# Value products of two steps issued in one run on TensorE, four places for the exponentials, expert weights loaded into the staging buffers

## The chip, the cores and the metric

The kernel runs on one core of a Trainium2 chip. The metric is device time in microseconds (us), from the start to the end of one execution; of several runs the median is given. Engines are named as the profile names them: PE is TensorE (PEld its weight loads), DVE is VectorE, ACT is ScalarE, POOL is GpSimd, SP is SyncE.

## What is computed

One transformer block on x of shape (8, 512, 256), in float32: cross-attention with 16 heads of 16 numbers each, then a mixture of 8 experts of which each token takes its two best.

```python
xn = layernorm(x)
q, k, v = xn @ wq.T + bq, ctx @ wk.T + bk, ctx @ wv.T + bv        # 16 heads of 16
probs = softmax(einsum('bthd,bshd->bhts', q, k) / 4)
x = x + (einsum('bhts,bshd->bthd', probs, v) as rows of 256) @ wo.T + bo
xf = layernorm(x)
cw = the two largest of softmax(xf @ router_w.T), scaled to sum 1
h = gelu(einsum('td,edh->teh', xf, w1))                            # 8 experts, hidden 1024
x = x + einsum('te,ted->td', cw, einsum('teh,ehd->ted', h, w2))
```

## The kernel before

Every engine has its own program, written out by hand, and semaphores tie them together. Nothing is scheduled by a planner: the order of the work on each engine is the order of the code.

**Attention** goes through 8 batches of 512 tokens, each in 16 steps (`batch`, `STEPS`). Step s is group g = s // 4 of four heads and a quarter kc = s % 4 of the 512 keys. In each step PE issues, for j = 0 to 3, two products of 512 columns in bf16. `score_a` (L1161) makes a tile of scores with queries on the partitions, of the head that is six steps ahead, into one of the two halves of PSUM tile `A`; DVE (`reduce`, L741) takes the maximum of each of its rows. `score_b` (L1170) makes the scores again with keys on the partitions, less that maximum, into one of the two halves of `Bp`; ACT (L625) writes their exponentials to `pT`. A half of `A` is free again when DVE has reduced it, so `score_a` of place k waits for the reduction of place k-2 (`S["red"]`); `score_b` waits in the same way for ACT's exponential of place k-2 (`S["exp"]`).

`values` (L1182) multiplies the exponentials of one step with the values: four float32 products of 32 rows of output each, one head each, which stand side by side on PE's columns, summed over the four steps of a group in PSUM tile `PV`. It stands in each step after the second pair of scores and after the step's `middle` pieces, and takes the exponentials of the step before. `pT` has two places (`s % 2`), so ACT's first exponential of step s waits for the values of step s-2 (`S["pv"]`). When a group is complete, ACT copies `PV` to `pvs` (`pv_copy`, in steps with s % 4 == 0).

**Other work of a batch** is spread over the steps: `middle(s)` stands between the second pair of scores and `values`, `end(s)` after the fourth pair. On PE these are projections of the next batch (L1080, L1088), transposes (L1067, L1100, L1107, L1123), the output projection (L1116) and the router (L1130). On DVE they are layer norm, residuals (L766), the rests of a split into bf16 parts (L734), the division by the softmax sum (L753, L757) and the routing of the batch before (L777 to L866, steps 11 to 15). On ACT they are copies out of PSUM, parts (L529), the high half of the expert weights (L582) and the issue of the rows of maxima by DMA (`max_rows`, L571).

**Expert weights** are split into two halves of 16 bits during attention: SP loads a part into `wst`, ACT and POOL split it into `wsh`, SP stores `wsh` to `wsp` in HBM (`prep`, `prep_out`, semaphore `S["wprep"]`).

**Experts.** The rows of each expert's tokens are scattered to `rows_d` in HBM by POOL (`scatter`, L426), and DVE makes tables of tiles of 128 rows (`S["tabs"]` is 1 when the counts are there, 2 when the tables are, for which it uses `wst` as room to work in). Then PE, ACT and DVE go through 68 tiles, expert by expert: `up` (L1309), GELU (L686), `down` (L1322), and POOL adds the result to the output by an indirect DMA (L486). SP loads each tile's rows to `xrow` (L312) once all scatters have landed, ACT copies them (`row_copy`), PE transposes them. The weights of an expert are one DMA of 2 MB from `wsp` into `whl[q]`, with q the expert's number modulo 2 (`load_weights`, L464, issued by POOL). In the kernel before, the two `whl` are buffers of their own, and the loads for experts 0 and 1 are issued one behind the other, ahead of the last batch's rows and scatter:

```python
load_weights(0, 0)
load_weights(1, 1)
rows(B - 1, False)
scatter(B - 1)
wait(pool, S["wprep"], 32 * E)
wait(pool, S["tabs"], 1)
wait(pool, S["x1_st"], 16 * B)
```

Of the kernel before, what the change touches and what calls it, by code (L numbers as in the profile page):

```python
# [24 lines left out]
P = 128  # L25
# [19 lines left out]
STEPS = 16  # L45
LEAD = 6
EPS = 1e-5
MAXT = 2 * N // P + E
# [3 lines left out]
def build(nc, x, ctxT, wqT, wkT, wvT, woT, bq, bk, bv, bo, rwT, w1, w2, out):  # L52
# [4 lines left out]
    with ExitStack() as ctx:  # L57
# [37 lines left out]
        vaug = sb("vaug", [P, 4, TT, 4, 32])  # L95
        pT = sb("pT", [P, 2, 4, T])
        pvs = sb("pvs", [P, T])
# [29 lines left out]
        wsh = sb("wsh", [P, 8 * HID], F16)  # L127
        whl = [sb(f"whl{q}", [P, 8 * HID], F16) for q in range(2)]

# [209 lines left out]
        def _(pool):  # L339
# [123 lines left out]
            def load_weights(e, q):  # L463
                pool.dma_start(whl[q][:], wsp[bass.ds(e, 1)].rearrange("a p n -> p (a n)")).then_inc(wld[q], 16)  # L464

            load_weights(0, 0)
            load_weights(1, 1)
            rows(B - 1, False)
            scatter(B - 1)


            wait(pool, S["wprep"], 32 * E)
            wait(pool, S["tabs"], 1)
            wait(pool, S["x1_st"], 16 * B)
# [24 lines left out]
        def _(act):  # L499
# [84 lines left out]
            def batch(b, first, last):  # L584
# [34 lines left out]
                for s in range(STEPS):  # L619
                    for j in range(4):  # L620
                        k = (16 * b + s) * 4 + j
                        act.wait_ge(S["b_done"], k + 1)
                        if j == 0 and not (first and s < 2):
                            act.wait_ge(S["pv"], 16 * b + s - 1)
                        nc.scalar.activation(pT[:, s % 2, j, :], Bp[:, j % 2, :], ACT.Exp).then_inc(S["exp"], 1)  # L625
                        if j == 1:
                            middle(s)
                        if s % 4 == 0 and j == 2 and not (first and s == 0):
                            pv_copy(4 * b + s // 4 - 1, first=(first and s == 4))
                    end(s)  # L630
# [427 lines left out]
        def _(pe):  # L1058
# [114 lines left out]
            def values(b, s, first):  # L1173
# [7 lines left out]
                for j in range(4):  # L1181
                    i_ = mm(PV[32 * j:32 * j + 32, :], vaug[:, g, kc, j, :], pT[:, s % 2, j, :],  # L1182
                            start=(kc == 0), stop=(kc == 3))
                i_.then_inc(S["pv"], 1)

            def batch(b, first, last):
# [55 lines left out]
                for s in range(STEPS):  # L1242
                    for j in range(4):
# [3 lines left out]
                        if j == 1:  # L1247
                            middle(s)
                            if not (first and s == 0):
                                values(b, s - 1, first)  # L1250
# [26 lines left out]
            batch(B - 1, False, True)  # L1277
            t = B - 1
            values(B, -1, False)
            pvt_piece(4 * B - 1, (S["attn_g"], 4 * B - 1))  # L1280
# [113 lines left out]
```

## Time and profile before

| | |
|---|---|
| Median of 3 runs | 1090.58 us (1089.99 to 1093.83) |
| The profiled execution | 1088.61 us, its span 1087.0 us |
| Attention (8 batches of 16 steps) | 50.32 to 631.74 us of the span |
| Tail of the last batch, routing, scatter | 631.74 to 678 us |
| 68 tiles of the experts | 678 us to the end |
| PE busy, mean granted clock | 964.6 us (89%), 0.958 of full speed |
| DVE, ACT, POOL busy | 729.7 (67%), 505.2 (46%), 420.6 us (39%) |

A row of the timeline reads: start, duration, engine, line of the code, instruction, tile written and tiles read, shapes, count. Where a row stands for several instructions its duration is from the first one's start to the last one's end. A bracket gives the idle time of the engine ahead of it and the work that ended it. PE's products overlap: one of 512 columns in bf16 shows as 0.38 us but the next starts 0.22 us after it.

### The profile page before, as it was taken

The numbers are of one execution on the slowest core, as the hardware profiler recorded it, in microseconds if no ns is written. First come the engines' busy times: TensorE is split into PE (matmuls) and PEld (weight loads), VectorE is DVE, ScalarE is ACT, GpSimd is POOL, SyncE is SP. The second block draws the span as 40 slices with busy tenths as digits, with TensorE's granted clock in tenths as the row PEclk, the third lists the DMA queues.
The fourth block names the chain that finished last, engine by engine and source line by source line (L and its number), as shares of the span: only waits on it lengthen the run. The fifth ranks groups of instructions, "written<-read, shape, count | busy, mean of one in ns | idle before, by whom it ended". The sixth has DMA issues, their size and how long they took to land.

```text
span 1087.0 us, 24522 instructions
## 1 busy us (share of the span) xinstructions
PE 964.6 (89%) x8084; PEld 587.1 (54%) x8085; DVE 729.7 (67%) x1726; ACT 505.2 (46%) x965; POOL 420.6 (39%) x417
## 2 busy tenths in 40 slices
PE   5699998998999989989989751999998999999995
PEld 2132443433423424433333220898898989898995
DVE  3777788888888888888887645454454545554553
ACT  3267675675675666756756631222222222222221
POOL 5016225644464265256443553122233323332332
PEclk9599999999999999999999885999999999999998
DMA  5846463763764545537636054235434353434332
GB/s 151 192 115 149 145 174 91 232 177 107 212 170 153 170 127 178 169 103 224 168 111 190 40 205 133 41 48 126 117 49 117 48 125 49 116 48 117 47 48 39
DMA packets 118473, 136.43 MB, mean 126 GB/s; under 512 B 30960, under 2 KB 108912, under 8 KB 115344
## 3 DMA queue, kind: packets, MB, share of 16 engines
q1 hardware_dynamic: 100928, 99.62, 33.6%
q0 software_dynamic: 14064, 34.51, 13.7%
q10 hardware_dynamic: 3424, 1.60, 0.6%
q8 instruction: 29, 0.48, 0.2%
q14 instruction: 28, 0.23, 0.1%
HBM read 83.05 MB, written 52.37 MB: 125 GB/s over the span
## 4 chain that ended last, share of the span: by engine, by line
PE 67%; DVE 13%; DMA 10%; ACT 4%; issue 3%; POOL 1%; SPq 1%; POOLq 0%; ACTq 0%; DVEq 0%
PE PV L1322 13%; PE A L1309 13%; PE PV L1182 11%; PE A L1161 9%; PE Bp L1170 7%; DVE mx L741 6%; PE M L1080 4%; DMA meta_in<-rows_d 4%; DMA out_rows<-pvs,meta_id 3%; PE M L1116 3%; PE M L1088 2%; ACT pT L625 2%; PE M L1130 1%; PE M L1100 1%; DMA qst<-mneg 1%
## 5 line engine op out<-in xcount | busy, mean ns | idle before, releaser
L741 DVE TENSOR_REDUCE mx<-A 128x1 f32<-128x512 f32 x512 | 336.3, 685 | 99.3 <-PE A L1161 96.8
L625 ACT ACTIVATE pT<-Bp 128x512 f32<-128x512 f32 x512 | 283.8, 597 | 172.4 <-PE Bp L1170 171.4
L1161 PE MATMUL A<-kst,qst 96*128 96x512 bf16 x512 | 204.7, 401 | 35.5 <-DVE mx L741 23.6
L486 POOL DMA_INDIRECT out_rows<-pvs,meta_id x68 | 112.6, 1656 | 289.6 <-DVE pvs L1044 256.2
L686 ACT ACTIVATE xt<-A 128x512 f32<-128x512 f32 x136 | 81.3, 598 | 266.6 <-DVE xnT L1037 252.3
L1170 PE MATMUL Bp<-qst,kst 98*128 98x512 bf16 x512 | 197.0, 387 | 8.2 <-DMA qst<-mneg 3.5
L1322 PE MATMUL PV<-whl,xnT 128*128 128x256 f16 x1632 | 191.0, 274 | 12.2 <-DVE xnT L1037 12.2
L1309 PE MATMUL A<-xT,whl 128*128 128x128 f16 x3264 | 195.1, 220 | 2.7 <-DVE xT L1027 1.9
L1309 PEld LDWEIGHTS A<-xT,whl 128*128 128x128 f16 x3264 | 189.1, 98 | 5.6 <-issue 3.2
L1161 PEld LDWEIGHTS A<-kst,qst 96*128 96x128 bf16 x512 | 49.8, 97 | 235.6 <-DVE mx L741 176.2
L1322 PEld LDWEIGHTS PV<-whl,xnT 128*128 128x128 f16 x1632 | 157.4, 98 | 31.4 <-DVE xnT L1037 13.6
L1182 PE MATMUL PV<-pT,vaug 128*32 128x512 f32 x1024 | 145.5, 619 | 1.0 <-ACT pT L625 1.0
L1043 DVE COPY meta_id<-meta_in 128x1 uint32<-128x1 uint32 x68 | 10.5, 154 | 182.2 <-DMA out_rows<-pvs,meta_id 88.7
L1037 DVE TENSOR_TENSOR xnT<-xt,xnT 128x512 f16<-128x512 f32 x136 | 94.1, 692 | 4.6
L376 POOL CAST parts<-rest 128x512 bf16<-128x512 f32 x32 | 19.5, 610 | 200.4 <-DVE rest L734 200.4
L1170 PEld LDWEIGHTS Bp<-qst,kst 98*128 98x128 bf16 x512 | 49.8, 98 | 55.5 <-ACT pT L625 17.6
L426 POOL DMA_INDIRECT rows_d<-row,slots_u x64 | 63.1, 986 | 35.0 <-issue 17.7
L400 POOL TENSOR_TENSOR wsh<-wst,wsh 128x512 f16<-128x512 f32 x64 | 74.0, 1157 | 5.3
L1035 DVE CAST xnT<-xt 128x512 f16<-128x512 f32 x136 | 56.9, 419 | 0.0
L387 POOL TENSOR_TENSOR vaug<-vn,bvb 128x256 f32<-128x256 f32 x32 | 22.7, 733 | 87.8 <-ACT vn L501 87.6
L398 POOL TENSOR_SCALAR wst<-wst 128x512 f32<-128x512 f32 x64 | 39.4, 616 | 24.8 <-ACT wsh L582 24.8
L501 ACT ACTIVATE xn<-xrow 128x256 f32<-128x256 f32 x70 | 28.6, 409 | 43.7 <-DMA xrow<-rows_d 43.7
(151 smaller groups left out, 925.5 us busy)
## 6 DMA issues: line engine op xcount, KB each, us to landing
wst<-in_w SPq DMA_DIRECT2D x16, 1024.0 KB, 7.5
wsp<-wsh SPq DMA_DIRECT2D x16, 1024.0 KB, 4.6
whl<-wsp POOLq DMA_DIRECT2D x8, 2048.0 KB, 9.5
xrow<-rows_d SPq DMA_DIRECT2D x71, 128.0 KB, 2.2
scr_k<-parts SPq DMA_DIRECT2D x48, 128.0 KB
kst<-scr_k SPq DMA_DIRECT2D x32, 192.0 KB, 4.0
scr_q<-parts SPq DMA_DIRECT2D x48, 128.0 KB
qst<-scr_q SPq DMA_DIRECT2D x32, 192.0 KB, 3.1
```

What stands on the lines that cost most here:

```text
L400: i_ = nc.gpsimd.tensor_tensor(wsh[:, lo:lo + T], a, wsh[:, hi:hi + T], ALU.subtract)
L426: pool.indirect_dma_start(rows_d, bass.IndirectOffsetOnAxis(slots_u[:, c * TT + tt:c * TT + tt + 1], axis=0), row[:, tt, :], None).then_in ...
L486: pool.indirect_dma_start(out, bass.IndirectOffsetOnAxis(meta_id[:, 0:1], axis=0), ys, None, compute_op=ALU.add).then_inc(S["scat"], 16)
L625: nc.scalar.activation(pT[:, s % 2, j, :], Bp[:, j % 2, :], ACT.Exp).then_inc(S["exp"], 1)
L686: nc.scalar.activation(hf[:, T * k:T * k + T], A[:, k, :], ACT.Gelu, scale=1.0 / WSC).then_inc(S["gelu"], 1)
L741: v.tensor_reduce(mx[:, (h // 4) % 2, h % 4, j:j + 1], A[:, j % 2, :], AX.X, ALU.max).then_inc(S["red"], 1)
L1037: v.tensor_tensor(hl[:, c], hf[:, c], hh[:, c], ALU.subtract).then_inc(S["hl_s"], 1)
L1161: mm(A[:, j % 2, :], qst[0:KS, g, h % 4, P * j:P * j + P], kst[0:KS, g, h % 4, :], start=True, stop=True).then_inc(S["a_done"], 1)
L1170: mm(Bp[:, j % 2, :], kst[0:KM, g, j, P * kc:P * kc + P], qst[0:KM, g, j, :], start=True, stop=True).then_inc(S["b_done"], 1)
L1182: i_ = mm(PV[32 * j:32 * j + 32, :], vaug[:, g, kc, j, :], pT[:, s % 2, j, :], start=(kc == 0), stop=(kc == 3))
L1309: i_ = mm(A[:, k, P * m:P * m + P], whl[q][:, (2 * wp + c) * HID + P * hc:(2 * wp + c) * HID + P * hc + P], xT[:, (2 * xp + c) * P:(2 * xp ...
L1322: i_ = mm(PV[:, 0:D], hp[:, P * hc:P * hc + P], whl[q][:, at:at + D], start=(hc == 0 and z == 0), stop=(hc == HC - 1 and z == 2))
```

## The change

`pT` has four places in place of two. PE issues `values` in even steps alone, for the two steps before it, in one run: eight products and no other between. The first batch has none in step 0, and the tail after the last batch issues the pair of its steps 14 and 15. ACT's first exponential of step s now waits for the values of step s-4.

The two weight buffers of the experts are no longer tiles of their own: `whl[0]` is `wsh`, `whl[1]` is `wst`, read as 16-bit numbers. So the load for expert 0 waits until the last half of the split weights has been stored (`S["wprep"]`), and the load for expert 1 moves behind the last batch's scatter and waits for the tables (`S["tabs"]` 2).

```diff
+PTN = 4
...
-        pT = sb("pT", [P, 2, 4, T])
+        pT = sb("pT", [P, PTN, 4, T])
...
-        whl = [sb(f"whl{q}", [P, 8 * HID], F16) for q in range(2)]
+        whl = [wsh, wst[:].bitcast(F16)]
...
+            wait(pool, S["wprep"], 32 * E)
             load_weights(0, 0)
-            load_weights(1, 1)
             rows(B - 1, False)
             scatter(B - 1)
...
-            wait(pool, S["wprep"], 32 * E)
-            wait(pool, S["tabs"], 1)
+            wait(pool, S["tabs"], 2)
+            load_weights(1, 1)
             wait(pool, S["x1_st"], 16 * B)
...
-                        if j == 0 and not (first and s < 2):
-                            act.wait_ge(S["pv"], 16 * b + s - 1)
-                        nc.scalar.activation(pT[:, s % 2, j, :], Bp[:, j % 2, :], ACT.Exp).then_inc(S["exp"], 1)
+                        if j == 0 and not (first and s < PTN):
+                            act.wait_ge(S["pv"], 16 * b + s - PTN + 1)
+                        nc.scalar.activation(pT[:, s % PTN, j, :], Bp[:, j % 2, :], ACT.Exp).then_inc(S["exp"], 1)
...
-                    i_ = mm(PV[32 * j:32 * j + 32, :], vaug[:, g, kc, j, :], pT[:, s % 2, j, :],
+                    i_ = mm(PV[32 * j:32 * j + 32, :], vaug[:, g, kc, j, :], pT[:, s % PTN, j, :],
                             start=(kc == 0), stop=(kc == 3))
...
-                            if not (first and s == 0):
+                            if s % 2 == 0 and not (first and s == 0):
+                                values(b, s - 2, first)
                                 values(b, s - 1, first)
...
             t = B - 1
+            values(B, -2, False)
             values(B, -1, False)
```

PE's order before, in steps 8 and 9 of a batch, from the value products of step 8 on (`PV` is their sum, `A` and `Bp` the two kinds of scores, `M` a shared PSUM tile):

```order
257 L1182 MATMUL PV<-pT,vaug 32x512 x4
258 L1161 MATMUL A<-kst,qst 128x512
259 L1170 MATMUL Bp<-qst,kst 128x512
260 L1161 MATMUL A<-kst,qst 128x512
261 L1170 MATMUL Bp<-qst,kst 128x512
262 L1161 MATMUL A<-kst,qst 128x512
263 L1170 MATMUL Bp<-qst,kst 128x512
264 L1161 MATMUL A<-kst,qst 128x512
265 L1170 MATMUL Bp<-qst,kst 128x512
266 L1123 MATMUL M<-ident,xn 128x128 x4
267 L1182 MATMUL PV<-pT,vaug 32x512 x4
268 L1161 MATMUL A<-kst,qst 128x512
```

The same place of PE's order in the changed kernel (its lines are one higher):

```order
245 L1183 MATMUL PV<-pT,vaug 32x512 x8
246 L1162 MATMUL A<-kst,qst 128x512
247 L1171 MATMUL Bp<-qst,kst 128x512
248 L1162 MATMUL A<-kst,qst 128x512
249 L1171 MATMUL Bp<-qst,kst 128x512
250 L1162 MATMUL A<-kst,qst 128x512
251 L1171 MATMUL Bp<-qst,kst 128x512
252 L1162 MATMUL A<-kst,qst 128x512
253 L1171 MATMUL Bp<-qst,kst 128x512
254 L1124 MATMUL M<-ident,xn 128x128 x4
255 L1162 MATMUL A<-kst,qst 128x512
256 L1171 MATMUL Bp<-qst,kst 128x512
```

Step 8 has eight value products where it had four, and in step 9 the scores follow the transposes directly.

POOL's order before, from the residual of the last batch to the first look into the table of counts (a bracket names the semaphores waited for):

```order
271 L405 TENSOR_TENSOR xr<-xr,bob 128x1024 [waits s_xr_in]
272 L426 DMA rows_d<-row,slots_u 33792x265 [waits s_xl,s_idw,s_cw_s,s_slot]
273 L426 DMA rows_d<-row,slots_u 33792x265 x7
274 L464 DMA whl<-wsp 128x8192 x2
275 L413 CAST row<-xn 128x4x256 [waits s_sct,s_xn2_s]
276 L415 TENSOR_TENSOR row<-xn,row 128x4x256 [waits s_xh]
277 L416 COPY row<-tok_id 128x4
278 L426 DMA rows_d<-row,slots_u 33792x265 [waits s_xl,s_idw,s_cw_s,s_slot]
279 L426 DMA rows_d<-row,slots_u 33792x265 x7
280 L477 TENSOR_LOAD tab_tiles [waits s_x1_st,s_tabs,s_wprep]
```

The same stretch of POOL's order in the changed kernel:

```order
271 L406 TENSOR_TENSOR xr<-xr,bob 128x1024 [waits s_xr_in]
272 L427 DMA rows_d<-row,slots_u 33792x265 [waits s_xl,s_idw,s_cw_s,s_slot]
273 L427 DMA rows_d<-row,slots_u 33792x265 x7
274 L465 DMA wsh<-wsp 128x8192 [waits s_wprep]
275 L414 CAST row<-xn 128x4x256 [waits s_sct,s_xn2_s]
276 L416 TENSOR_TENSOR row<-xn,row 128x4x256 [waits s_xh]
277 L417 COPY row<-tok_id 128x4
278 L427 DMA rows_d<-row,slots_u 33792x265 [waits s_xl,s_idw,s_cw_s,s_slot]
279 L427 DMA rows_d<-row,slots_u 33792x265 x7
280 L465 DMA wst<-wsp 128x8192 [waits s_tabs]
```

The second load of weights has moved from ahead of the last eight scatters to behind them.

## Rows read from the trace of the kernel before

**Rows 1.** The page: busy time of the engines, and the chain that ended last.

```profile
PE 964.6 (89%) x8084; PEld 587.1 (54%) x8085; DVE 729.7 (67%) x1726; ACT 505.2 (46%) x965; POOL 420.6 (39%) x417
PE 67%; DVE 13%; DMA 10%; ACT 4%; issue 3%; POOL 1%; SPq 1%; POOLq 0%; ACTq 0%; DVEq 0%
```

**Rows 2.** Windows, one batch each: busy time of each engine, granted clock, DMA.

```profile
core 0: us, PE busy (x) PEld busy (x) DVE busy (x) ACT busy (x) POOL busy (x), PEclk, DMA share, GB/s
339.48:415.29 75.81, 70.92 (x366) 28.52 (x364) 63.87 (x153) 48.86 (x95) 37.10 (x40) 0.98 0.56 161
415.29:489.45 74.16, 69.34 (x365) 27.98 (x364) 63.80 (x153) 48.85 (x95) 37.04 (x40) 1.00 0.57 165
```

**Rows 3.** Timeline of PE, steps 8 and 9 of the fifth batch.

```profile
378.37 0.38 PE L1170 MATMUL Bp<-qst,kst 98*128 98x512 bf16 x1
378.68 1.06 PE L1182 MATMUL PV<-pT,vaug 128*32 128x512 f32 x8
379.68 0.39 PE L1161 MATMUL A<-kst,qst 96*128 96x512 bf16 x1
...
384.16 0.38 PE L1161 MATMUL A<-kst,qst 96*128 96x512 bf16 x1
384.38 0.38 PE L1170 MATMUL Bp<-qst,kst 98*128 98x512 bf16 x1
384.60 0.60 PE L1123 MATMUL M<-ident,xn 128*128 128x128 f32 x4
```

**Rows 4.** Timeline of DVE, step 9 of that batch.

```profile
382.57 0.68 DVE L741 TENSOR_REDUCE mx<-A 128x1 f32<-128x512 f32 x1
```

**Rows 5.** Timeline of ACT, step 9.

```profile
383.25 0.63 ACT L501 ACTIVATE xn2T<-M 128x512 f32<-128x512 f32 x1
```

**Rows 6.** Timelines of DVE and PE, step 3.

```profile
352.82 0.68 DVE L741 TENSOR_REDUCE mx<-A 128x1 f32<-128x512 f32 x1
354.13 0.38 PE L1161 MATMUL A<-kst,qst 96*128 96x512 bf16 x1
```

**Rows 7.** Timelines of ACT, DVE and PE, step 7.

```profile
373.34 1.17 ACTq L571 DMA_DIRECT2D qst<-mneg  x2
374.61 1.08 ACT L625 ACTIVATE pT<-Bp 128x512 f32<-128x512 f32 x2 [0.59 <-PE Bp L1170]
374.82 1.40 DVE L741 TENSOR_REDUCE mx<-A 128x1 f32<-128x512 f32 x2
375.55 0.39 PE L1161 MATMUL A<-kst,qst 96*128 96x512 bf16 x1
```

**Rows 8.** Timelines of DVE and PE, step 11.

```profile
391.71 0.68 DVE L741 TENSOR_REDUCE mx<-A 128x1 f32<-128x512 f32 x1
393.43 0.69 DVE L741 TENSOR_REDUCE mx<-A 128x1 f32<-128x512 f32 x1 [0.33 <-PE A L1161]
393.45 0.38 PE L1161 MATMUL A<-kst,qst 96*128 96x512 bf16 x1
```

**Rows 9.** Timelines of DVE and PE, step 13.

```profile
401.11 0.68 DVE L741 TENSOR_REDUCE mx<-A 128x1 f32<-128x512 f32 x1
401.84 0.39 PE L1161 MATMUL A<-kst,qst 96*128 96x512 bf16 x1 [0.24 <-DVE mx L741]
```

**Rows 10.** Windows of 4 us around step 14 of the fifth and the sixth batch.

```profile
404.00:408.00 4.00, 3.98 (x17) 1.50 (x18) 2.48 (x9) 1.02 (x2) 0.00 (x0) 0.57 0.02 4
478.00:482.00 4.00, 3.02 (x19) 1.07 (x19) 3.90 (x14) 1.79 (x3) 0.14 (x1) 1.00 0.01 2
```

**Rows 11.** Start of the experts: timeline of POOL, chain of waits, first row load.

```profile
672.26 0.97 POOL L426 DMA_INDIRECT rows_d<-row,slots_u  x1 [0.30 <-issue]
675.89 2.08 DMA xrow<-rows_d
```

**Rows 12.** DMA issues of 739 to 741 us: KB each, us to landing.

```profile
whl<-wsp POOLq DMA_DIRECT2D x1, 2048.0 KB, 9.6
xrow<-rows_d SPq DMA_DIRECT2D x1, 128.0 KB, 9.0
```

## The prediction

> **What bounds the kernel now.** The page first: PE is busy 89% of the span and makes up 67% of the chain that ended last, DVE 13% [rows 1]. That average mixes attention and experts, so next come the windows of one batch each: of 74.16 us PE is busy 69.34, DVE 63.80, ACT 48.85 [rows 2]. PE's figure counts the overlapped ends of products, and DVE is busy 86% of the time. Two engines near their limit, tied by only two halves of `A`, cannot drift apart: whenever PE does something else for longer than DVE's backlog of two reductions lasts, DVE idles, and the reductions it then owes hold PE. So the timeline has to be read step by step. In attention it repeats: of the six middle batches three take 74.2 us or less, three 75.8 to 75.9.
>
> The rule that PE obeys can be read from step 13: DVE's reduction starts at 401.11, PE waits, and the score product two places on starts at 401.84 [rows 9]. So a `score_a` can start **0.73 us after the start of the reduction two places back**. Likewise a `score_b` starts no earlier than 0.65 us after the exponential two places back (estimated from ACT's 0.60 us and the same hand-over).
>
> **What a pair costs in an even step.** Last product before the values 378.37, values 378.68 (eight records, since each float32 product runs in two passes), next score 379.68 [rows 3]: 1.31 us, less the 0.22 us that the product before takes (384.16 to 384.38 [rows 3]) is 1.09 us for one value block. Inside it the second pass starts about 0.45 us after the first: the block shows as 1.06 us, its last pass 0.59 of that, 0.02 goes to the stagger of the four. A second block directly behind therefore adds two passes, **0.91 us**, and 0.18 us are saved each time, the cost of going into and out of the products of 32 columns. The bounds are 0.85 us (no gap at all) and 1.09 us (nothing saved). There are 7 + 7 x 8 + 1 = 64 pairs.
>
> The Trainium skill (TensorEngine Tiling (Array Packing), Key Properties) says that changing the tiling mode drains TensorE, while going from tile to tile does not. By that rule alone the change would gain at every pair; the row above shows a drain of that kind, and its size, 0.18 us.
>
> **What the odd step gives back.** Taking the block out of an odd step lets the two scores behind it start earlier, unless they would wait anyway. For each odd step I compare the start of the last `score_a` with the start of the reduction two places back plus 0.73 us; the difference is what the odd step can give.
>
> - Step 3: 354.13 - 352.82 - 0.73 = 0.58 [rows 6]. DVE did a rest (L734) between two reductions, so it is late. The same two rows of steps 1, 5 and 15 lie 1.16, 1.23 and 1.28 us apart: 0.43, 0.50, 0.55.
> - Step 9: 384.16 - 382.57 - 0.73 = 0.86 [rows 3, 4], but the transposes behind the scores need ACT's copy, which starts at 383.25 and takes 0.63 [rows 5], so they move from 384.60 [rows 3] to about 383.95: 0.65.
> - Step 7: 375.55 - 374.82 - 0.73 = 0 [rows 7]. ACT is late too: it issues the rows of maxima until 374.51, its first exponential of the step starts at 374.61, and the third `score_b` could not start before 375.26. The value block filled this wait.
> - Step 11: 393.45 - 391.71 - 0.73 = 1.01, but DVE only idled 0.33 ahead of the next reduction [rows 8], and from there to step 14 DVE is what is waited for (routing). 0.33.
> - Step 13: the reduction ends PE's wait although a value block stands ahead of it [rows 9]: 0.
>
> Together 0.43 + 0.58 + 0.50 + 0 + 0.65 + 0.33 + 0 + 0.55 = 3.04 us a batch. After a pair of blocks both helpers have caught up, as they have after one, so nothing else comes back. Eight pairs cost 8 x 0.91 = 7.28. **Net +4.2 us a batch**, six batches **+25.4**. Ends: without the corrections of steps 9 and 11 the gain is 3.93, net +3.35; if nothing came back +7.28.
>
> The first batch has seven pairs and no routing or rest of an earlier batch; the last has no `score_a` after step 9, and there ACT's pace covers what moves. A step with no other work on DVE comes out even. For both with the tail I take +3 us (ends 0 and +8.4, a middle batch's price). **Attention +28.4 us.**
>
> What else moves there costs nothing: ACT's wait for a free place of `pT` is for values of four steps back, which are issued at the latest in step s-2 and so are long done. `PV` is complete in the same steps as before (4, 8, 12, 0), so ACT's copy, POOL's `vaug` and the transposes of `pvs` stay where they are.
>
> **Expert weights.** Load 0 keeps its place on POOL; its new wait is for stores that ACT and POOL finished feeding by step 10, so 0. If they came late there would still be the whole tail, some 38 us from its issue at about 642 us to expert 0's first product at about 680. Load 1 goes behind the last scatter, issued at 672.26 [rows 11], so at about 673.5; its wait for the tables ends while the scatters are being issued. SP is waiting for the scatters to land and issues the first row load at 675.89; it takes 2.08 us, and everything stands behind it [rows 11]. Now 2 MB are under way beside it. The nearest rows: with a weight load of 9.6 us just issued, a row load of the same 128 KB took 9.0 [rows 12], that is, it landed with the weights. So it would land near 683.2 in place of 678.0: **+5.2 us**. Ends: 0 (not disturbed) and +9. Expert 1 needs its weights some 50 us later, so they are no wait.
>
> The Trainium skill (DMA: Bandwidth & Descriptors, Queues, rings and completion order) says that each DMA engine takes turns between its queues packet by packet. By that a row load that shares evenly would take at most twice 2.08 us, and this term would be +2.1; the 9.0 us row speaks against an even share.
>
> **Sum.** 28.4 + 5.2 = +33.6 on the profiled execution's 1088.61 us gives 1122.2. The median of the runs lies 2.0 us above that execution: **1124 us**, 3.1% slower. A measurement of this kernel can tell about 0.5% from no change.
>
> **The rivals.**
>
> 1. *PE alone is the bound, and the drains are saved (faster).* For it: 67% of the chain, and 0.18 us at each of 64 pairs. It decides if the score products of odd steps really move up by the full 1.09 us, the point being that DVE's next reduction is not late. Then -11.5 + 5.2 = -6.3: 1084 us. Against it: six of eight odd steps have DVE or ACT late, by the rows above. 0.08.
> 2. *It comes out even.* DVE's lateness in odd steps is partly owed to the value block itself, and a freer order lets it recover more than I read. Attention 0, +5.2: 1096 us, on the border between no change and slower. 0.10.
> 3. *The clock falls more often.* In step 14 of three middle batches the granted clock was at its lower level for part of the time, 0.57 over 4 us against 1.00 [rows 10], and those batches took 1.65 us longer [rows 2]. Ahead of it lies the stretch in which PE waits for DVE. With the values gone from step 13, PE is idle more there. If four more batches fall, 4 x 1.65 us, and seven doubled blocks run at half speed, 7 x 0.91: +13 on my forecast, 1137 us. None falling would give -5. 0.12.
> 4. *The change does not do what it says.* The order of the instructions shows eight value products in a run, so 0.02.
>
> **How the numbers follow.** The forecast has 0.68. Its own bounds: 3.35 to 4.9 us a batch, 0 to 9 us for the row load, -5 for the clock give about 1110 to 1135. The range reaches towards rival 2 and over most of rival 3: 1101 to 1138. Faster by over 0.5%: rival 1 and a little of the rest, 0.08. Within 0.5%: half of rival 2 and rival 4, 0.08. Slower: 0.84.
>
> **What would show it.** Each pair as sixteen records in about 1.97 us, the next score 1.9 us after its start. DVE idle ahead of the reduction behind a pair longer by 0.9 us, in odd steps shorter or gone; middle batches of 78 to 80 us with DVE's busy time unchanged. PE waiting for ACT in step 7. The first row load taking 7 to 8 us. I am wrong if batches take 72 to 74 us (rival 1), if a pair takes 2.2 us, or if the row load lands in 2 to 4 us.

## The result and the profile after

| | before | after |
|---|---|---|
| Median of 4 runs, on the same chip | 1090.6 us | 1128.56 us (1126.43 to 1133.64) |
| Ratio | | 1.0355 (95% interval 1.032 to 1.039) |
| Profiled execution, its span | 1088.61, 1087.0 us | 1126.43, 1124.8 us |
| Attention, first to last `score_b` | 581.4 us | 611.5 us |
| From there to the first `up` product | 48.8 us | 56.2 us |
| 68 tiles of the experts, to the end | 406.4 us | 406.3 us |
| Mean granted clock | 0.958 | 0.944 |

The change makes the kernel 3.5% slower. The prediction was 1124 us, in a range of 1101 to 1138. Of the 37.8 us on the span, 30.1 are in attention, 7.4 in front of the experts.

The page of the changed kernel first, busy times and the chain of waits. The shares of PE and of the DMAs in the chain are down by 3 points each, those of DVE and ACT are up by 3 and 2 [rows 1]:

```profile
PE 982.1 (87%) x8084; PEld 601.3 (53%) x8085; DVE 725.2 (64%) x1726; ACT 505.5 (45%) x965; POOL 421.8 (38%) x417
PE 64%; DVE 16%; DMA 7%; ACT 6%; issue 3%; POOL 1%; SPq 1%; ACTq 1%; POOLq 0%; DVEq 0%
```

Windows of the changed kernel, the fourth to the sixth batch. The fifth and sixth answer to [rows 2]: 79.19 for 75.81 us, 77.94 for 74.16, and DVE has no more to do (63.37, 62.01 us busy):

```profile
277.34:358.33 80.99, 74.24 (x365) 29.99 (x364) 62.87 (x154) 48.85 (x95) 37.12 (x40) 0.94 0.52 151
358.33:437.52 79.19, 71.29 (x365) 29.50 (x364) 63.37 (x154) 48.84 (x95) 37.22 (x40) 0.98 0.54 154
437.52:515.46 77.94, 71.41 (x365) 29.29 (x364) 62.01 (x154) 48.77 (x95) 37.09 (x40) 0.98 0.55 157
```

Timeline of PE in the changed kernel, steps 7 and 8 of the fifth batch:

```profile
394.12 0.38 PE L1171 MATMUL Bp<-qst,kst 98*128 98x512 bf16 x1
394.63 0.39 PE L1162 MATMUL A<-kst,qst 96*128 96x512 bf16 x1
395.59 0.39 PE L1171 MATMUL Bp<-qst,kst 98*128 98x512 bf16 x1 [0.57 <-ACT pT L626]
...
398.70 0.38 PE L1171 MATMUL Bp<-qst,kst 98*128 98x512 bf16 x1
399.01 1.92 PE L1183 MATMUL PV<-pT,vaug 128*32 128x512 f32 x16
400.87 0.39 PE L1162 MATMUL A<-kst,qst 96*128 96x512 bf16 x1
```

The pair takes 1.86 us to the next score, where one block took 1.00 [rows 3]: the second block costs 0.86 us. In step 7, where the block is gone, PE now stands idle for ACT instead.

Timelines of DVE and of ACT at the same place. DVE runs out of work during the pair, 0.93 us; ACT issues the maxima from 393.67 and starts its exponential at 394.94, as before [rows 7]:

```profile
401.30 1.89 DVE L742 TENSOR_REDUCE mx<-A 128x1 f32<-128x512 f32 x3 [0.93 <-PE A L1162]
...
393.67 1.17 ACTq L572 DMA_DIRECT2D qst<-mneg  x2
394.94 1.09 ACT L626 ACTIVATE pT<-Bp 128x512 f32<-128x512 f32 x2 [0.59 <-PE Bp L1171]
```

Windows from the first `score_b` of one step to that of the next, steps 12, 13 and 14 of that batch in the changed kernel, with PE's timeline in step 13:

```profile
415.45:420.69 5.24, 4.04 (x25) 1.03 (x24) 4.42 (x10) 2.07 (x5) 4.99 (x8) 1.00 1.03 225
420.69:425.54 4.85, 2.50 (x9) 0.54 (x8) 4.75 (x12) 2.85 (x6) 2.86 (x3) 1.00 0.00 0
425.54:433.49 7.95, 7.85 (x47) 3.82 (x46) 5.47 (x19) 2.75 (x6) 0.00 (x0) 0.79 0.01 3
...
422.73 0.39 PE L1162 MATMUL A<-kst,qst 96*128 96x512 bf16 x1 [0.78 <-DVE mx L742]
422.95 0.38 PE L1171 MATMUL Bp<-qst,kst 98*128 98x512 bf16 x1
424.54 0.39 PE L1162 MATMUL A<-kst,qst 96*128 96x512 bf16 x1 [1.21 <-DVE mx L742]
```

Step 13 has no values, and PE is busy 2.50 of 4.85 us, waiting for DVE; in step 14 the clock falls, that is, the granted clock goes to its lower level (1.2 in place of 2.4 GHz), and the step runs at that level for part of the time.

The same three windows in the sixth batch, where the fall stands in step 12:

```profile
494.72:501.47 6.75, 5.66 (x25) 1.15 (x23) 4.54 (x10) 1.96 (x5) 6.50 (x9) 0.75 0.77 176
501.47:504.84 3.37, 2.50 (x10) 0.72 (x9) 3.27 (x12) 2.89 (x6) 1.36 (x2) 1.00 0.01 2
504.84:511.42 6.58, 6.34 (x46) 3.31 (x45) 5.37 (x19) 2.73 (x6) 0.00 (x0) 1.00 0.02 5
```

Step 12 is 1.51 us longer than in the fifth batch, but step 13 is 1.48 shorter; DVE is busy 3.27 us there in place of 4.75. (Why is read at pairs_to_10.) Step 14 without a fall takes 6.58 us, against 5.73 in the batches of the kernel before that have none, which is the pair's 0.86.

The chain of waits at the start of the experts, first the landing of the scatters in the kernel before, where the row load took 2.08 us [rows 11], then both in the changed kernel, with the DMA issue there (KB, us to landing):

```profile
672.26 3.43 DMA rows_d<-row,slots_u
...
705.93 4.56 DMA rows_d<-row,slots_u
710.70 5.20 DMA xrow<-rows_d
...
wst<-wsp POOLq DMA_DIRECT2D x1, 2048.0 KB, 8.7
```

POOL issued that load at 706.90, so it landed at about 715.6 by its 8.7 us; the row load landed at 715.90, beside its end.

By step, as the mean of the six middle batches (the second to the seventh), in us (length of a step from its first `score_b` to the next one's; `pairs_only` is the first experiment below):

| step | 0 | 1 | 2 | 3 | 4 | 5 | 6 | 7 | 8 | 9 | 10 | 11 | 12 | 13 | 14 | 15 |
|---|---|---|---|---|---|---|---|---|---|---|---|---|---|---|---|---|
| before | 3.15 | 5.01 | 3.69 | 5.60 | 6.11 | 5.01 | 5.11 | 4.59 | 3.15 | 4.17 | 5.55 | 3.61 | 4.21 | 4.79 | 6.53 | 4.57 |
| after, less before | +0.86 | -0.41 | +0.86 | -0.56 | +0.48 | -0.48 | +0.86 | -0.01 | +0.86 | -0.61 | +0.88 | -0.42 | +1.56 | -0.24 | +1.24 | -0.54 |
| pairs_only, less before | +0.86 | -0.41 | +0.86 | -0.56 | +0.48 | -0.48 | +0.86 | -0.01 | +0.86 | -0.61 | +0.88 | -0.42 | +1.75 | -0.66 | +0.71 | -0.53 |

### The profile page after: what moved, and what is told of

Same layout as the page of the kernel before. It is cut to its first block, busy times and chain, and to the rows that moved or that the text cites. A ratio compares the mean times of both kernels' runs of the same rounds, so it can differ in the third digit from the quotient of the medians.

```text
span 1124.8 us, 24519 instructions
## 1 busy us (share of the span) xinstructions
PE 982.1 (87%) x8084; PEld 601.3 (53%) x8085; DVE 725.2 (64%) x1726; ACT 505.5 (45%) x965; POOL 421.8 (38%) x417
## 4 chain that ended last, share of the span: by engine, by line
PE 64%; DVE 16%; DMA 7%; ACT 6%; issue 3%; POOL 1%; SPq 1%; ACTq 1%; POOLq 0%; DVEq 0%
PE PV L1325 14%; PE A L1312 13%; PE PV L1183 11%; DVE mx L742 9%; PE A L1162 7%; PE Bp L1171 5%; PE M L1081 4%; DMA meta_in<-rows_d 3%; PE M L1117 3%; ACT pT L626 3%; PE M L1089 2%; PE M L1131 1%; DMA out_rows<-pvs,meta_id 1%; PE M L1101 1%; PE M L1300 1%
## 5 line engine op out<-in xcount | busy, mean ns | idle before, releaser
L742 DVE TENSOR_REDUCE mx<-A 128x1 f32<-128x512 f32 x512 | 332.6, 683 | 132.1 <-PE A L1162 130.7
L1183 PE MATMUL PV<-pT,vaug 128*32 128x512 f32 x1024 | 134.0, 620 | 0.0
L1325 PE MATMUL PV<-wst,xnT 128*128 128x256 f16 x816 | 98.0, 278 | 6.7 <-DVE xnT L1038 6.7
L1312 PE MATMUL A<-xT,wsh 128*128 128x128 f16 x1632 | 98.7, 221 | 2.9 <-DVE xT L1028 1.9
L1312 PEld LDWEIGHTS A<-xT,wsh 128*128 128x128 f16 x1632 | 95.5, 99 | 4.8 <-issue 3.4
L1325 PE MATMUL PV<-wsh,xnT 128*128 128x256 f16 x816 | 94.7, 273 | 3.9 <-DVE xnT L1038 3.9
L1312 PE MATMUL A<-xT,wst 128*128 128x128 f16 x1632 | 96.7, 219 | 0.0
L1312 PEld LDWEIGHTS A<-xT,wst 128*128 128x128 f16 x1632 | 93.8, 98 | 1.0 <-issue 0.2
L1325 PEld LDWEIGHTS PV<-wst,xnT 128*128 128x128 f16 x816 | 79.9, 100 | 17.6 <-DVE xnT L1038 7.5
L1325 PEld LDWEIGHTS PV<-wsh,xnT 128*128 128x128 f16 x816 | 78.2, 98 | 13.0 <-DVE xnT L1038 4.4
L427 POOL DMA_INDIRECT rows_d<-row,slots_u x64 | 63.2, 988 | 35.3 <-issue 17.7
```

The source lines that it names most:

```text
L427: pool.indirect_dma_start(rows_d, bass.IndirectOffsetOnAxis(slots_u[:, c * TT + tt:c * TT + tt + 1], axis=0), row[:, tt, :], None).then_in ...
L742: v.tensor_reduce(mx[:, (h // 4) % 2, h % 4, j:j + 1], A[:, j % 2, :], AX.X, ALU.max).then_inc(S["red"], 1)
L1312: i_ = mm(A[:, k, P * m:P * m + P], whl[q][:, (2 * wp + c) * HID + P * hc:(2 * wp + c) * HID + P * hc + P], xT[:, (2 * xp + c) * P:(2 * xp ...
L1325: i_ = mm(PV[:, 0:D], hp[:, P * hc:P * hc + P], whl[q][:, at:at + D], start=(hc == 0 and z == 0), stop=(hc == HC - 1 and z == 2))
```

## The experiments

The theory: in attention a pair costs its second block whole, and the step left without values gives back only what DVE or ACT are not late by; in front of the experts the late load of weights holds the first row load. The rivals: the shared weight buffers do more than that; each pair costs alike, wherever it stands; a long run of values is dear in itself; the clock does it.

"Both loads early" means that `whl[1]` is a buffer of its own again and both loads stand where they stood:

```diff
-        whl = [wsh, wst[:].bitcast(F16)]
+        whl = [wsh, sb("whl1", [P, 8 * HID], F16)]
...
             load_weights(0, 0)
+            load_weights(1, 1)
...
-            wait(pool, S["tabs"], 2)
-            load_weights(1, 1)
+            wait(pool, S["tabs"], 1)
```

### The two halves of the change

**pairs_only**: the changed kernel with both loads early.

> The pairs and the four places alone: the buffer of expert 0 lies on the staging buffer, that of expert 1 is its own again and both loads are issued where they were. My theory (the loss is in attention, the late load adds a few us at the start of the experts): about +33 us on the kernel before, the changed kernel less 4 to 5; the first row load takes 2.1 us. Rival (the shared buffers hurt more than the pairs): +20 us or less.

Measured: 1118.99 us, ratio 1.0301 to the kernel before (1.0238 to 1.0364), on medians +33.2 us. Attention took 610.6 us (+29.1), and its steps are those of the changed kernel but for the ones where the clock fell (12 to 14). The first row load took 2.17 us. So the pairs hold nearly all of the loss.

**weights_only**: shared buffers and the late load, single values, two places.

```diff
-PTN = 4
+PTN = 2
...
-                            if s % 2 == 0 and not (first and s == 0):
-                                values(b, s - 2, first)
+                            if not (first and s == 0):
                                 values(b, s - 1, first)
...
-            values(B, -2, False)
```

> The shared weight buffers and the late load alone, values one step at a time with two places. My theory: +4 to +5 us on the kernel before, all of it between the last scatter and the first row load's landing (row load 5 us in place of 2.1, scatters landing 1 us later); attention unchanged within 1 us. Rival (the DMA engines take turns evenly between the two loads and nothing is lost, the changed kernel's loss there being the clock): +2 us or less.

Measured: 1.0061 (1.0025 to 1.0098), on medians +5.9 us. Attention is the same to 0.1 us in every middle batch. The chain of this run shows the first row load at 6.92 us, in place of 2.08; from the last `score_b` to the first `up` product it is 52.8 us in place of 48.8. The expectation of 4 to 5 us holds for the trace (+4.0), and the runs allow 2.7 to 10.6. The rival that the two loads share evenly falls: a row load would then take at most about 4.2 us.

```profile
671.78 2.58 DMA rows_d<-row,slots_u
674.57 6.92 DMA xrow<-rows_d
```

**late_load**: shared buffers, single values, four places, and POOL waits for the first row load as well.

```diff
             wait(pool, S["tabs"], 2)
+            wait(pool, S["xrow_in"], 16)
             load_weights(1, 1)
```

> Shared weight buffers, values one step at a time, four places, and the load for expert 1 waits also for the first row load to land. My theory: the 4 to 5 us of the late load come back almost whole, since expert 1 needs its weights 50 us later: within 1 us of the kernel before. Against it: the second and third row loads now run beside it, and the first tile's small loads; if those matter it stays at +3 us or more.

Measured: 1.0024 (0.9994 to 1.0055). The row load is back at 2.03 us and the stretch in front of the experts at 48.4 us:

```profile
670.78 2.54 DMA rows_d<-row,slots_u
673.53 2.03 DMA xrow<-rows_d
```

So sharing the buffers is all but free if the load stays clear of the first row load. That the interval's middle is not quite at 1 I can't tell from noise.

PE's order in attention is here that of the kernel before, and yet only one of the six middle batches has a fall of the clock, against three. In the fifth batch, where steps 12 to 14 took 16.30 us before, at a mean clock of 0.90, they took:

```profile
394.20:408.93 14.73, 12.03 (x71) 4.45 (x71) 14.26 (x39) 8.00 (x16) 7.65 (x10) 1.00 0.34 75
```

So the number of falls differs between executions too, and a count from one profiled execution is to be read with care.

**four_places**: four places, single values, both loads early.

> Four places for the exponentials, values one step at a time, both loads early. My theory: no difference (within 1 us), since ACT never waits for values through the two places. Rival (ACT did wait there, and the four places give something that the pairs take away): 3 us or more faster than before.

Measured: 1.0001 (0.9971 to 1.0032). Every middle batch is within 0.12 us of before. The places alone do nothing.

### One pair in a batch

In each of these three runs all values are single but for one pair; both loads early. For step 8:

```diff
-                            if s % 2 == 0 and not (first and s == 0):
-                                values(b, s - 2, first)
+                            if s != 7 and not (first and s == 0):
+                                if s == 8:
+                                    values(b, s - 2, first)
                                 values(b, s - 1, first)
...
-            values(B, -2, False)
```

> One pair in a batch: no values in step 7, two in step 8, all others single; both loads early, four places. My theory (step 7 gives nothing back because ACT is late): 8 x 0.9 = +7 us. Rival (pairs cost alike wherever they stand, 33/64 us each): +4 us. Rival (the pair saves its drain): -1.5 us.

Measured: 1.0028 (0.9997 to 1.0059), +2.9 us on medians, less than the +7 expected. In the trace step 7 keeps its length (-0.01) and step 8 is 0.86 us longer, in every middle batch.

> One pair in a batch: no values in step 9, two in step 10, all others single; both loads early, four places. My theory (step 9 gives back 0.65 of 0.91 us): +1 to +3 us. Rival (pairs cost alike wherever they stand): +4 us. Rival (the pair saves its drain): -1.5 us.

Measured: 0.9993 (0.9954 to 1.0033), +1.6 us on medians. Step 9 is 0.61 us shorter, step 10 0.87 longer.

In both profiled executions steps 12 to 14 ran at the full clock in all six middle batches, where the kernel before had three falls, which made step 14 0.80 us shorter on the mean; with the pair in step 10, step 12 is 0.27 us shorter as well. Whether the other executions had no falls either isn't known: those of pair_at_8 have mean clocks of 0.960 to 0.965, all near the upper end of what the kernel before has (0.952 to 0.964), those of pair_at_10 spread over 0.954 to 0.963. So the ratios alone don't decide between +0.85 and +0.26 us a batch; the steps do: the two pairs don't cost alike, and steps 7 to 10 moved as they do in the run with all pairs.

**pair_at_12**, one pair in step 12, none in step 11.

> One pair in a batch: no values in step 11, two in step 12, all others single; both loads early, four places. The clock fell in steps 12 to 14 of every middle batch where step 12 had a pair and step 13 no values, and in none where steps 11 to 15 had single values. If the pair in step 12 alone does it: step 11 0.4 us shorter, step 12 0.5 to 1 us longer, and a fall in at least five of the six middle batches. If it takes the empty step 13 as well: at most three falls, as in the kernel before. In all 0 to +10 us.

Measured: 1.0109 (1.001 to 1.0208), +15.2 us on medians, above the 0 to 10 expected. Step 11 is 0.42 us shorter, step 12 2.57 longer, and there is a fall of the clock in all six middle batches, five times in step 12. In the one batch with step 12 at the full clock it took 5.50 us, 1.29 more than before; I had expected 0.5 to 1. Windows over steps 12 to 14 of the fifth batch, first of this run, then of the run with pairs in steps 2 to 10 alone:

```profile
400.99:417.52 16.53, 14.53 (x79) 5.10 (x77) 13.49 (x39) 7.55 (x15) 8.12 (x10) 0.90 0.34 81
...
405.19:419.65 14.46, 12.02 (x70) 4.45 (x70) 14.00 (x39) 7.99 (x16) 7.39 (x10) 1.00 0.28 70
```

So in this execution the falls came with the pair in step 12 alone, without an empty step 13 behind it: the first of the two cases that the expectation set out. The sixth batch of the changed kernel says the same, as its fall stands ahead of the empty step. One of the four executions of this run has a mean clock of 0.961 and took 1092.99 us, so it probably had fewer falls.

**pairs_to_10**: pairs in steps 2 to 10, single values from step 11 on and in step 0.

```diff
-                            if s % 2 == 0 and not (first and s == 0):
-                                values(b, s - 2, first)
+                            if (s % 2 == 0 or s > 10) and not (first and s == 0):
+                                if 0 < s < 11:
+                                    values(b, s - 2, first)
                                 values(b, s - 1, first)
...
-            values(B, -2, False)
```

> Pairs in steps 2 to 10 alone (five a batch), single values in steps 11 to 15 and 0; full reductions, both loads early. My theory (each pair costs 0.86 us less what its odd step gives, wherever the others stand): steps 1 to 10 as in the run with all pairs, +1.9 us a middle batch, steps 11 to 15 as in the kernel before except for the clock, together +12 to +16 us. If the clock's falls in steps 12 to 14 come from the pair in step 12 and the empty step 13, there are at most three in the six middle batches, as before. Rival (the falls come from the whole order with pairs): one in every middle batch, and +20 us or more.

Measured: 1.0169 (1.0129 to 1.0209), +19.0 us on medians, above my 12 to 16; attention itself took 594.6 us, +13.1. The profiled execution is 20.2 us longer than that of the kernel before: of the rest 4.2 lie in the experts, where only the place of one weight buffer is another, and 2.3 in front of them. Steps 1 to 10 are those of the run with all pairs within 0.01 us, save step 4: +0.93 for +0.48, since in five of the six middle batches it took 7.2 to 7.3 us in place of 6.6 to 6.8. No middle batch had a fall of the clock in steps 12 to 14, so all these pairs together don't bring the falls.

Step 4 can be read from the traces. Its transposes wait for DVE's layer norm, in front of which stands a chain of four small operations on `nt`. Transposes of step 4 in the fifth batch of before, after and pairs_to_10; then operations of POOL and DVE in after, then in pairs_to_10:

```profile
358.84 0.63 PE L1067 MATMUL M<-ident,xn 128*128 128x128 f32 x4 [1.08 <-DVE xn L726]
377.93 0.63 PE L1068 MATMUL M<-ident,xn 128*128 128x128 f32 x4 [0.57 <-DVE xn L727]
367.25 0.63 PE L1068 MATMUL M<-ident,xn 128*128 128x128 f32 x4 [1.18 <-DVE xn L727]
...
374.97 1.18 POOL L379 TENSOR_TENSOR parts<-rest,parts 128x512 bf16<-128x512 f32 x1
375.16 1.02 DVE L718 TENSOR_SCALAR nt<-nt 128x4 f32<-128x4 f32 x1
...
363.12 0.75 POOL L388 TENSOR_TENSOR vaug<-vn,bvb 128x256 f32<-128x256 f32 x1
363.49 0.41 DVE L712 TENSOR_TENSOR nt<-nt 128x4 f32<-128x4 f32 x1
363.79 0.62 POOL L377 CAST parts<-rest 128x512 bf16<-128x512 f32 x1
363.93 0.51 DVE L716 SCALAR_TENSOR_TENSOR nt<-mv,nt 128x4 f32<-128x4 f32 x1
364.50 1.17 POOL L379 TENSOR_TENSOR parts<-rest,parts 128x512 bf16<-128x512 f32 x1
364.68 1.00 DVE L720 TENSOR_TENSOR nt<-nt 128x4 f32<-128x4 f32 x1
```

Alone such an operation on `nt` takes 0.15 to 0.22 us. Begun while one of POOL's operations is under way it lasts until about 0.05 us behind POOL's end at most, unless its own time is longer. The changed kernel's chain is held so by one of POOL's operations and takes 1.63 us; that of pairs_to_10 is held by all three and takes 2.23; before it was held by two and took 2.00. In the second batch POOL is done earlier, the chain takes 1.0 to 1.1 us in all three runs, and the pair in step 4 costs 0.8 us in both. No run moved POOL's work alone, but the reading holds in each of the six batches of the three traces.

The same is seen in step 13 of the changed kernel, where POOL splits expert weights beside DVE's routing. POOL and DVE in the fifth batch, then in the sixth, where the fall in step 12 had put DVE's part behind most of POOL's:

```profile
422.47 1.16 POOL L401 TENSOR_TENSOR wsh<-wst,wsh 128x512 f16<-128x512 f32 x1
422.59 1.09 DVE L796 TENSOR_TENSOR rt<-rt,sm 128x32 f32<-128x32 f32 x1
...
501.76 1.15 POOL L401 TENSOR_TENSOR wsh<-wst,wsh 128x512 f16<-128x512 f32 x1
502.62 0.35 DVE L796 TENSOR_TENSOR rt<-rt,sm 128x32 f32<-128x32 f32 x1
```

In both DVE's operation ends 0.05 or 0.06 us behind POOL's. This operation and one more (0.73 us against 0.18) make up 1.29 of the 1.48 us by which DVE's busy time in step 13 came down.

### Is it DVE's lateness?

**short_single** and **short_pairs**: both loads early, single values and pairs, with

```diff
-                v.tensor_reduce(mx[:, (h // 4) % 2, h % 4, j:j + 1], A[:, j % 2, :], AX.X, ALU.max).then_inc(S["red"], 1)
+                v.tensor_reduce(mx[:, (h // 4) % 2, h % 4, j:j + 1], A[:, j % 2, 0:T // 2], AX.X, ALU.max).then_inc(S["red"], 1)
```

> Both loads early, values one step at a time, and DVE's reductions look at the first 256 of the 512 columns of each score tile (the maxima are taken over half of the keys). It is the base for the next run. A reduction should take about 0.35 us less the fixed part, against 0.60 from start to start; attention gets shorter by what DVE held it, 10 to 40 us.

> Pairs of values with the same halved reductions (maxima over half of the keys). My theory (pairs cost because DVE runs out of work during a pair and is late after it): with short reductions DVE is late no more, so against the run with halved reductions and single values the pairs cost at most 8 us (ACT's lateness in step 7 remains, 0.9 us a batch), against 33 with full reductions, and may gain. Rival (a long stretch of values is dear in itself, or ACT is what starves): still +25 us or more.

Measured: short_single 1074.96 us (0.985 of before, 0.9778 to 0.9922), short_pairs 1093.98 us (1.0039, 1.0002 to 1.0075). The pairs still cost 19 us on medians; the two intervals together allow about 12 to 29, and the profiled executions lie 25.6 apart. So the 8 us that I had allowed are out, and the rival's 25 can't be told from what was measured. The steps have to decide. By step, short_pairs less short_single: steps 1, 3, 5, 15 now give back 0.90, 0.72, 1.01, 0.84 us, where they gave 0.41, 0.56, 0.48, 0.54, and the pairs of steps 0, 2, 6, 8 and 10 cost 0.86 to 0.88 as before. So in these four DVE's lateness was what kept the gain. Step 7 still gives nothing and step 9 still 0.61: there it isn't DVE. Step 11 got 0.41 us longer, at the full clock, which I haven't taken apart. And steps 12 to 14 together went from 13.70 to 16.12 us, the clock at its lower level for a part in all six batches. Windows over these three steps in the fifth batch, short_single, then short_pairs:

```profile
385.92:399.61 13.69, 12.02 (x69) 4.45 (x70) 12.23 (x39) 7.94 (x16) 7.15 (x10) 1.00 0.29 69
...
399.71:416.77 17.06, 15.39 (x78) 5.91 (x78) 11.16 (x37) 7.44 (x14) 6.50 (x8) 0.80 0.26 47
```

Of the 23.2 us that the six middle batches lost between the two runs, 14.5 are in these steps. So the larger part of the loss is there, and my expectation had left the clock out; what these steps would cost at the full clock no batch of short_pairs shows.

**short_late_rows**: short_pairs, and ACT issues the rows of maxima in the middle of the next step.

```diff
+                    if s % 4 == 3 and not (last and s == 15):
+                        max_rows(4 * b + s // 4 + 1, (s // 4 + 1) % 4)
                     if s in (4, 5) and not last:
                         xnT_copy(n, s - 4, False)
...
-                    if s % 4 == 2 and not (last and s == 14):
-                        max_rows(4 * b + s // 4 + 1, (s // 4 + 1) % 4)
```

> The run with pairs and halved reductions (maxima over half of the keys), and ACT issues its two DMAs of maxima in the middle of the step after, behind the second exponential, in place of at the end of steps 2, 6, 10 and 14. With short reductions step 7 still gave nothing back. If ACT's issue is what held it there, step 7 becomes 0.5 to 0.8 us shorter in every batch and the others keep their length within 0.1 us. If another thing holds step 7 (the projection ahead of it, DVE's layer norm), it stays at 4.6 us.

Measured: 1.0201 (1.0159 to 1.0243), 1110.4 us: slower than short_pairs. Step 7 is 0.34 us shorter, less than expected. Timeline of PE in step 7 of the fifth batch, short_pairs, then short_late_rows:

```profile
376.96 0.38 PE L1162 MATMUL A<-kst,qst 96*128 96x512 bf16 x1
...
379.08 0.39 PE L1171 MATMUL Bp<-qst,kst 98*128 98x512 bf16 x1 [0.84 <-ACT pT L626]
...
381.45 0.38 PE L1162 MATMUL A<-kst,qst 96*128 96x512 bf16 x1
...
382.89 0.39 PE L1171 MATMUL Bp<-qst,kst 98*128 98x512 bf16 x1
383.51 0.39 PE L1162 MATMUL A<-kst,qst 96*128 96x512 bf16 x1 [0.24 <-DVE mx L742]
```

From the step's first score to the third `score_b` it is 2.12 us in the first and 1.44 in the second, and PE's 0.84 us of waiting for ACT are gone; then the fourth `score_a` waits for DVE. ACT's issue did hold step 7, and DVE is next in line even with halved reductions. The loss elsewhere is 3.7 us in the last batch and, in the middle batches, in steps 11 and 12 (+2.20 and +1.69 us), to which the clock's falls moved in all six batches, and steps 13 and 14 gave 1.41 and 1.09 back. Why step 11 is longer by more than that I haven't taken apart.

### Does a long stretch of other work cost by itself?

**moved**: no pairs, both loads early, four places; in steps 2, 10 and 11 the values stand behind the fourth pair of scores.

```diff
-                            if s % 2 == 0 and not (first and s == 0):
-                                values(b, s - 2, first)
+                            if s not in (2, 10, 11) and not (first and s == 0):
                                 values(b, s - 1, first)
+                        if j == 3 and s in (2, 10, 11):
+                            values(b, s - 1, first)
```

> No pairs. In steps 2, 10 and 11 the values stand behind the fourth pair of scores in place of the second, four places for the exponentials, both loads early. My theory (PE must not stay away from the scores for longer than DVE's two reductions): in these steps a piece and a value block stood side by side (1.6 to 3.0 us), apart they let DVE work, so step 10 gets 0.4 to 1 us shorter and the three together 0.5 to 2 us a batch, 4 to 14 us in all. Rival (the stretch's length does not matter, only PE's own work): 0.

Measured: 1.0003 (0.9968 to 1.0037). Step 10 got 0.13 us longer, steps 2 and 11 0.21 and 0.20 shorter, step 4 0.17 longer. The expectation was wrong: parting a piece from a value block gains nothing. In step 10 of the kernel before PE is busy 5.17 of 5.55 us already, so DVE's idle time there cost little. That fits the theory that not the length of PE's absence decides but whether DVE and ACT are late when it comes back.

No run was clearly faster than the kernel before, apart from those that leave work out.

## Why the prediction was right, and where it wasn't

- **A second block costs 0.91 us**: 0.86. Within the bounds, near the lower one (0.85, no gap between passes). Over eight pairs that is 0.4 us a batch less than I counted.
- **What odd steps give back**: predicted 0.43, 0.58, 0.50, 0, 0.65, 0.33, 0, 0.55 for steps 1 to 15, measured 0.41, 0.56, 0.48, 0.01, 0.61, 0.42, 0.24, 0.54, together 3.27 for 3.04. The readings of steps 1 to 9 and 15 held within 0.04 us, that of step 11 missed by 0.09. The 0.24 of step 13 is owed to falls of the clock in the step before it; in the fifth batch, with step 12 at the full clock, step 13 took 4.85 us for 4.79, so there the predicted 0 held.
- **"Nothing else comes back"** missed 0.38 us in step 4. In the changed kernel DVE's layer norm for step 4 is held by less of POOL's work, and PE waits 0.57 us for it in place of 1.08. Where all of POOL's work holds it, as in pairs_to_10, nothing comes back and step 4 costs 0.93. The prediction did not look at POOL there.
- **Who is late**: short_pairs showed DVE for steps 1, 3, 5 and 15; short_late_rows showed ACT's issue of the maxima for step 7, with DVE right behind. For step 9 (ACT's copy) the runs only agree, since halved reductions left it at 0.61.
- **Net +4.2 us a middle batch**: +4.33, and +26.0 for the six against +25.4. That the sum is this close is in part luck, since terms were off in opposite ways: the block by -0.4 us a batch and step 4 by -0.4; the clock by about +0.6, which I had in rival 3 and not in the sum; and step 12, which at the full clock is 1.03 us longer and not 0.91, with steps 11 and 13 for the rest.
- **The clock**: rival 3 named the place and the mechanism (PE idle in steps 12 and 13, then a fall), but gave it 0.12 and +13 us on top. The changed kernel has falls in all six middle batches where the kernel before had three; steps 12 to 14 take 18.10 us on the mean, against 15.53 before and 14.73 in its three batches without a fall. No batch of the changed kernel is without one, but each of the three steps stands at the full clock in some batch: 5.24, 4.85 and 6.59 us, 16.68 together. By this estimate the order costs 1.95 us and the falls add 1.41, where they added 0.80 before. So the mechanism was no alternative to the forecast but a part of it, at a smaller price than rival 3's: about +0.6 us a batch of the +2.57 for these steps. I had PE's empty step 13 as the trigger; in pair_at_12, and in the sixth batch of the changed kernel, the falls came without it. What sets them off is open.
- **Ends, +3 us**: first batch +2.9, last +1.2, so +4.1.
- **Start of the experts, +5.2 us**: the mechanism was right, as the row load landed with the weights. From the last scatter to that landing it is 9.97 us in place of 5.71, so +4.3: the row load took 3.1 us more (5.20, not the 7 to 8 that I had expected), and the scatters landed 1.1 us later (4.56 for 3.43 us on the chain). That 1.1 is not shown to come from the load: in weights_only, with the same load behind them, the scatters landed in 2.58 us, yet the row load's landing came 9.7 us after the last scatter all the same. The other 3.2 us of the stretch's +7.4 are ahead of the scatters, where the output projection ran partly at the lower clock. That last part I had not counted; pairs_only, with no late load, has 2.5 us of it, but runs with single values vary there too (moved: 53.3 us in place of 48.8), so it isn't tied to the pairs.
- **Rival 1 (drains saved)**: the saving is real, 1.09 - 0.86 = 0.23 us for each pair, even more than the 0.18 I read. By the Trainium skill (TensorEngine Tiling (Array Packing), Key Properties) changing the tiling mode drains TensorE, so staying in one mode should save something, and the trace agrees, with these 0.23 us. It was outweighed, since the time saved on PE is only worth something where no one else is late.
- **Rival 2 (even)** fell, and so did the even share of the DMA engines (weights_only: 6.92 us against at most 4.2).
- **The range**: the bounds that the prediction names add up to 1109 and 1132 us, not to about 1110 and 1135, and its 4.9 us a batch is not derived. The measured 1128.56 lies inside either.

## What to carry to other kernels

Before two blocks of work are joined to save a switch, ask of each place that is left empty what the block covered there: take the producer's start plus the hand-over time, and compare it with the start of the instruction that waits. Where engines are tied by two buffers and two of them are near their limit, a block that sits in the other's wait is free, and moved elsewhere it costs its whole length. Look also at the engine that seems idle enough: here POOL's timing moved step 4 by up to 0.6 us. And a transfer that nobody needs for 50 us can still be dear if it is issued just ahead of a small one that everybody waits for.

## What the runs showed of the hardware that I had not expected

- A second run of four column products in float32 directly behind the first adds 0.86 us, that is 0.43 for each of its two passes of 512 columns, while going in and out of such products costs 0.23 us.
- Whether the granted clock falls hangs on small things, on the order and on the execution. With one pair in step 8 or 10, or pairs in steps 2 to 10, it stayed up through steps 12 to 14 of all six middle batches (14.46 to 14.78 us); with the order of the kernel before it fell in three of them, in late_load's execution in one; with one pair in step 12 it fell in all six (16.3 to 17.7 us). A batch with a fall is 1.65 us longer in the kernel before [rows 2], twice what the pair itself costs. In the changed kernel a fall in step 12 cost next to nothing (16.70 us for the three steps of the sixth batch), as DVE's work right behind it was held by less of POOL's.
- A small operation of DVE on `nt` that begins while an elementwise operation of POOL is under way ends when POOL's does: 1.00 to 1.02 us in place of 0.16 or 0.17 in step 3 of the fifth batch. An operation of DVE's routing shows the same beside POOL's splitting: 1.09 us in one batch, 0.35 in another, each time to POOL's end.
- A row load of 128 KB issued 0.3 to 5.4 us behind a load of 2 MB takes 3.9 to 9.8 us in the changed kernel in place of 2.1: 9.79 when issued 0.66 us behind it, 5.20 at 3.8 us, 3.91 at 5.4. It lands within 0.3 us of the large one, in one case 1.1 us behind it. One issued 0.14 us ahead of the large load took 2.28.
